# Second accumulator joins z: all adds on VectorE, TensorE only transposing, ScalarE summing values and squares of every second round

## The chip, the cores and the metric

One core of one Trainium2 chip runs the whole program. The metric is the device time of one execution in microseconds (us); the figure for a kernel is the median of its runs. Beside it stands one execution taken by the hardware profiler, whose trace is read here.

## The reference

A small graph network in two layers; the second one matters here. With `x` the output of the first layer (50000 nodes, 128 features) and `agg` the edge features summed onto their source nodes:

```python
agg = jax.ops.segment_sum(edge_attr, src, num_segments=x.shape[0])
h = jnp.concatenate([x, agg], axis=1)
h = _bn(jax.nn.silu(h @ W1 + b1), g1, be1)
h = _bn(jax.nn.silu(h @ W2 + b2), g2, be2)
return h @ W3 + b3
```

`_bn` normalises every feature by its mean and variance over all 50000 nodes, so these two numbers per feature have to be complete before the product with `W2` can start.

## The kernel before

The nodes are worked on in rounds of 1024: 128 partitions by 8 rows ("chunks" of 128 nodes). There are 48 full rounds and a tail. Two rounds make a step: `par` 0 and `par` 1 of step n, n from 0 to 23, and step 24 holds the tail alone. The program has stages A and B (first layer, first half of the second, with all gathers and scatters), C, F and G; every engine has its own in-order instruction list, and semaphores with the names in brackets (`transposed`, `added`, `silu`, `stats`) tie them together. SyncE (SP) issues the loads, in order.

When stage C begins, z holds `x @ W1a` transposed (features on partitions, nodes along the row, 1024 columns a round), most rounds in the SBUF tile `zT`, some in DRAM (`z_dram`), from where SP fetches them one after another; and `acc2`, in DRAM, holds what the edges add, nodes on partitions. Stage C does, for each round:

- SP loads 512 KB of `acc2` into one of four buffers (`xin` and `res`, two halves each, L568). A buffer is loaded again as soon as TensorE is done with it (`reload_c` waits for `transposed`). Between these loads SP also issues the fetches (`fetch`, L743), the late loads of z (L731) and two stores to `zz_dram` (L737, `store_z`, which waits for `silu` and `stats` of its round).
- TensorE (`round_c`) puts the round's sum into PSUM, where there are four places of two banks (`ps4[odd][par]`). For chunks 5 to 7 it brings z in with an identity product (L1703) and adds the chunks of `acc2` to it (L1706); chunks 0 to 4 it only transposes (L1709). A place is free again when the round two steps back was added and went through Silu (`added`, `silu`).
- VectorE (`add_c`, L1489) adds chunks 0 to 4 to z in place.
- ScalarE (`silu_c`) applies Silu to chunks 5 to 7 from PSUM (L1119) and to chunks 0 to 4 in place (L1123).
- VectorE takes the mean and variance of each half round with two BN_STATS (`count_batch`, L1478), one round late: after the add of (n, 0) those of (n-1, 1), after the add of (n, 1) those of (n, 0). Twice (`gather_stats`) it folds the entries so far into one with BN_AGGR (L1504), at the end (`fold`, L1519) into the final mean and variance.

`walk_c` walks the 25 steps in the same order on every engine: written out where the place of z changes, in loops elsewhere.

Of the kernel before, what the change touches and what calls it, by code (L numbers as in the profile page):

```python
# [34 lines left out]
def gnn_layers(nc, x, src, dst, edge_attr, WlT, WrT, W1, b1, g1, be1, W2, b2, g2, be2, W3, b3, out):  # L35
# [44 lines left out]
    DVE_C = 5  # L80
    assert ROWS <= DVE_C < CHUNKS
# [50 lines left out]
    with ctx:  # L132
# [102 lines left out]
        bn = sb("bn", [P, 2, 8])  # L235

# [54 lines left out]
        s_set = sem("eps_then_zeros_then_names_set")  # L291
# [80 lines left out]
        def split_c(tail):  # L372

            if tail:
                return [(slice(0, ROWS), NODE_TAIL), (slice(ROWS, DVE_C), NODE_TAIL)], \
                    (slice(DVE_C, CHUNKS), NODE_TAIL)
            return [(slice(0, DVE_C), P)], (slice(DVE_C, CHUNKS), P)

# [74 lines left out]
        def returned(i, par, tail, fetched):  # L453

            if fetched:
                return s_fetched, 16 * (2 * (i - KEPT) + par + 1)
            return late(i, par, tail, 1) if type(i) is int and i >= KEPT_LATER else None

# [506 lines left out]
        def _(act):  # L965
# [202 lines left out]
        def _(dve):  # L1168
# [303 lines left out]
            def count_batch(ph, n, i, par, tail, place=z_later):  # L1472

                dve.wait_ge(*this(ph["silu"], par, n))
                for half in range(2):
                    p = NODE_TAIL if tail else P
                    c = slice(half * ROWS, (half + 1) * ROWS)
                    ins = nc.vector.bn_stats(bst[:, bass.ds((2 * i + par) * 2 + half, 1), :]  # L1478
                                             .rearrange("p a s -> p (a s)"), place(i, par)[:, c, 0:p])
                ins.then_inc(ph["stats"][par], 1)  # L1480

            def add_c(n, i, half, odd, par, tail, fetched):
# [4 lines left out]
                for c, p in split_c(tail)[0]:  # L1487
# [3 lines left out]
                if par:  # L1491
                    count_batch(C, n, i, 0, False)
                elif type(n) is not int:
                    count_batch(C, n - 1, i - 1, 1, False)
                elif n > 0:
                    count_batch(C, n - 1, iteration_c(n - 1), 1, False)

            def gather_stats(k, first, end, stats, *counted):
# [3 lines left out]
                for par in range(2):  # L1502
                    dve.wait_ge(*this(stats, par, counted[par]))
                link(nc.vector.bn_aggr(bn[:, k, 0:2], bst[:, first:end, :].rearrange("p a s -> p (a s)")))  # L1504
                entry = bst[:, end - 1, :].rearrange("p (h s) -> p h s", s=3)
                nc.vector.memset(entry[:, :, 0], n / 2)
# [279 lines left out]
```

## Time and profile before

| what | value |
|---|---|
| median of 3 runs | 1412.17 us (1407.15 to 1416.75) |
| the profiled execution | 1405.86 us, of which the span is 1403.5 us |
| first `acc2` load of stage C issued | 1058.62 us |
| first product of stage F | 1184.45 us |

The span runs from the first to the last instruction that the profile shows; the profiled execution took 2.4 us more than its span. Times of the trace count from the start of the span. Engines are PE (TensorE; PEld its weight loads), DVE (VectorE), ACT (ScalarE), POOL (GpSimd) and SP; a "q" behind a name means the engine's queue of DMA issues.

### The profile page before, as it was taken

What the parts mean: (1) busy time and instruction counts of PE and PEld (TensorE: products, weight loads), DVE (VectorE), ACT (ScalarE), POOL (GpSimd) and SP (SyncE); (2) the same over time, 40 slices, a digit from 0 to 9 for tenths busy, and PEclk for the clock granted to TensorE, in tenths of its full rate; (3) what the DMA queues carried; (4) which work ended last, traced back from release to release, by engine and by line L of the source; (5) the groups of instructions that cost most, each with busy time, mean ns of one, the idle gap of its engine ahead of it and who ended that gap; (6) DMA issues with size and microseconds to landing.
All of it is one profiled execution on the core that took longest, in us unless ns stands there. A gap on an engine that the chain in (4) does not pass through costs nothing.

```text
span 1403.5 us, 22736 instructions
## 1 busy us (share of the span) xinstructions
PE 1043.6 (74%) x5520; PEld 747.4 (53%) x5520; DVE 1069.5 (76%) x4684; ACT 856.9 (61%) x1688; POOL 879.3 (63%) x625
## 2 busy tenths in 40 slices
PE   0227777777766666666988898988878889999876
PEld 0125555555544545454655565555546766447775
DVE  2428888888876766766999999998865878788766
ACT  1227677776765566543787777777774546668710
POOL 7778888888888888876677777777770000002543
PEclk9969999999998898887999999999989999999999
DMA  9988888877766666667899999989978985215999
GB/s 330 371 298 209 218 216 226 206 163 160 169 153 154 132 140 155 139 145 169 215 237 221 255 234 231 232 226 251 220 183 287 369 310 181 90 60 225 418 418 371
DMA packets 184862, 315.37 MB, mean 225 GB/s; under 512 B 21905, under 2 KB 73527, under 8 KB 184771
## 3 DMA queue, kind: packets, MB, share of 16 engines
q1 hardware_dynamic: 116602, 266.54, 55.0%
q0 software_dynamic: 62720, 38.57, 22.8%
q10 hardware_dynamic: 5448, 9.29, 1.9%
q8 instruction: 27, 0.44, 0.1%
q14 instruction: 65, 0.52, 0.1%
HBM read 163.49 MB, written 150.84 MB: 224 GB/s over the span
## 4 chain that ended last, share of the span: by engine, by line
POOL 36%; DMA 27%; issue 14%; PE 12%; SPq 4%; DVE 3%; ACTq 1%; ACT 1%; POOLq 0%; DVEq 0%
POOL acc L898 21%; POOL acc L918 9%; DMA acc<-zT,target_b 8%; POOL xin L876 6%; DMA acc<-tabs,target_b 6%; PE ps L1739 6%; DMA zT<-x_dram 5%; SPq L617 3%; DMA xin<-acc 2%; DMA acc<-bst 2%; PE ps L1703 1%; PE ps L1706 1%; DMA res<-acc 1%; PE ps L1749 1%; PE ps L1709 1%
## 5 line engine op out<-in xcount | busy, mean ns | idle before, releaser
L1600 PE MATMUL ps<-zT 128*128 128x512 f32 (+5 forms) x784 | 270.2, 495 | 135.6 <-ACT zT L1037 125.6
L898 POOL DMA_INDIRECT acc<-zT,tabs x196 | 316.1, 1613 | 67.2 <-issue 61.9
L1600 PEld LDWEIGHTS ps<-zT 128*128 128x128 f32 (+1 forms) x784 | 162.5, 214 | 266.3 <-issue 141.7
L1353 DVE BATCH_NORM_STATS2 zT<-zT 128x6 f32<-128x128 f32 (+1 forms) x384 | 78.9, 279 | 167.4 <-DMA zT<-in_x_dram 167.4
L918 POOL DMA_INDIRECT acc<-zT,target_b x100 | 156.4, 1564 | 49.5 <-issue 23.1
L918 POOL DMA_INDIRECT acc<-tabs,target_b x96 | 150.7, 1569 | 55.3 <-issue 25.8
L876 POOL DMA_INDIRECT xin<-in_x_dram,tabs x140 | 141.2, 1009 | 42.6 <-issue 41.8
L1592 PE MATMUL ps<-ident,zT 128*128 128x128 f32 (+1 forms) x784 | 112.0, 289 | 43.3 <-ACT zT L989 43.3
L1633 PE MATMUL ps<-wr,hT 128*128 128x128 f32 (+1 forms) x784 | 101.7, 286 | 32.7 <-DVE zT L1344 32.7
L1592 PEld LDWEIGHTS ps<-ident,zT 128*128 128x128 f32 (+1 forms) x784 | 93.2, 150 | 56.8 <-ACT zT L989 54.1
L1478 DVE BATCH_NORM_STATS2 bst<-zT (+1 forms) x168 | 107.2, 682 | 18.5 <-ACT zT L1140 17.3
L1633 PEld LDWEIGHTS ps<-wr,hT 128*128 128x128 f32 (+1 forms) x784 | 98.4, 200 | 39.5 <-issue 36.7
L997 ACT ACTIVATE hT<-ps 128x1024 f32<-128x1024 f32 (+1 forms) x100 | 99.6, 999 | 25.7 <-PE ps L1592 25.7
L989 ACT ACTIVATE zT<-zT 128x128 f32<-128x128 f32 (+1 forms) x288 | 115.3, 479 | 0.0
L1749 PE MATMUL ps<-w,zT 128*128 128x128 f32 x768 | 96.9, 283 | 21.8 <-DVE zT L1556 20.5
L955 POOL TENSOR_TENSOR zT<-zT,b3b 128x1024 f32 (+1 forms) x21 | 50.6, 2411 | 99.0 <-DMA zT<-x_dram 99.0
L1262 DVE SCALAR_TENSOR_TENSOR zT<-ps,src_tab,zT 128x128 f32<-128x128 f32 (+1 forms) x196 | 95.6, 543 | 21.6 <-PE ps L1645 21.3
L1749 PEld LDWEIGHTS ps<-w,zT 128*128 128x128 f32 x768 | 91.0, 196 | 28.3 <-issue 24.4
L1676 PE MATMUL ps<-hT,w1a 128*128 128x512 f32 (+1 forms) x196 | 96.2, 614 | 3.6 <-ACT hT L997 3.6
L1262 DVE SCALAR_TENSOR_TENSOR zT<-zT 128x128 f32<-128x128 f32 (+1 forms) x196 | 96.6, 549 | 1.7
L1004 ACT ACTIVATE zT<-ps 128x512 f32<-128x512 f32 (+1 forms) x98 | 57.8, 590 | 64.7 <-PE ps L1600 57.5
L982 ACT ACTIVATE zT<-zT,eps 128x12 f32<-128x12 f32 x98 | 29.5, 301 | 109.8 <-DVE zT L1373 95.1
(201 smaller groups left out, 2283.7 us busy)
## 6 DMA issues: line engine op xcount, KB each, us to landing
acc<-bst SPq DMA_DIRECT2D x12, 2112.0 KB, 20.5
acc<-bst SPq DMA_DIRECT2D x48, 528.0 KB
zT<-in_x_dram SPq DMA_DIRECT2D x48, 512.0 KB, 6.5
zT<-acc SPq DMA_DIRECT2D x48, 512.0 KB, 4.5
zT<-x_dram SPq DMA_DIRECT2D x42, 512.0 KB, 9.8
out_dram<-zT SPq DMA_DIRECT2D x42, 512.0 KB, 10.5
zT<-row_dram SPq DMA_DIRECT2D x49, 256.0 KB, 5.7
zT<-in_edge_attr_dram SPq DMA_DIRECT2D x48, 256.0 KB
```

The lines of the kernel that those rows point to most:

```text
L876: pool.indirect_dma_start(row_ring[:, k % RING, j, :], None, x, bass.IndirectOffsetOnAxis(ap=icol[:, c:c + 1], axis=0)).then_inc(s_ring[k ...
L898: pool.indirect_dma_start(acc1, bass.IndirectOffsetOnAxis(ap=target_a[:, k, j:j + 1], axis=0), v[:, j, :], None, compute_op=ALU.add).then_ ...
L918: pool.indirect_dma_start(acc2, bass.IndirectOffsetOnAxis(ap=target_b[:, k, j:j + 1], axis=0), vrow_b[k % RING][:, j, :], None, compute_op ...
L989: ins = nc.scalar.activation(to[0:p, c, :], t[0:p, c, :], ACT.Identity, bias=nm[0:p, par, k:k + 1], scale=rs[0:p, par, k:k + 1])
L997: ins = nc.scalar.activation(hT[:, par, c, 0:p], psR[:, c, 0:p], ACT.Relu)
L1262: ins = nc.vector.scalar_tensor_tensor(same[0:p, par, at:at + j + 1, 0:p], row[0:p, 0:j + 1, 0:p], columns_of(ph, i, par)[0:p, 0, j:j + 1] ...
L1478: ins = nc.vector.bn_stats(bst[:, bass.ds((2 * i + par) * 2 + half, 1), :] .rearrange("p a s -> p (a s)"), place(i, par)[:, c, 0:p])
L1592: ins = nc.tensor.transpose(ps_t[:, c, 0:p], t[0:p, c, :], ident[0:p, 0:p])
L1600: ins = nc.tensor.matmul(psA[:, 0:j + 1, 0:p], t[0:p, j, :], same[0:p, par, at:at + j + 1, 0:p], start=(j == ROWS - 1), stop=(j == 0))
L1633: ins = nc.tensor.matmul(psQ[0:q, c, :], hT[:, par, c, 0:q], wr[:, :], start=True, stop=True)
L1676: ins = nc.tensor.matmul(psQ[:, c, 0:q], w1a[:, :], hT[:, par, c, 0:q], start=True, stop=True)
L1749: ins = nc.tensor.matmul(ps2[par][0:q, c, :], g_place(i, par)[:, c, 0:q], w3[:, :], start=True, stop=True)
```

## The change

TensorE now transposes all eight chunks of a round and neither reads z nor waits for it. VectorE adds the whole round (1024 columns) to z. ScalarE applies Silu to the whole round in one instruction. For rounds with `par` 1 of steps 0 to 22, VectorE takes no statistics: the Silu of ScalarE also writes the sum of its results, and one step later, behind the Silu of (n+1, 0), a Square instruction writes the sum of the squares (about a shift, the mean of round (0, 0)); its full output goes into the PSUM place of the same round and is not used. `stats` of `par` 1 is raised by this Square, and TensorE waits for it before it reuses a place of `par` 1. At the end VectorE turns the sums into one statistics entry (`take_over_sums`). The statistics table of stage C has 53 entries in place of 98.

```diff
-    DVE_C = 5
+    COUNTED_C = IT - 1
...
             def silu_c(n, i, half, odd, par, tail, fetched):
                 act.wait_ge(*this(C["added"], par, n))
-                act.wait_ge(*this(C["transposed"], par, n))
-                c, p = split_c(tail)[1]
-                nc.scalar.activation(z_later(i, par)[:, c, 0:p], ps4[odd][par][:, c, 0:p], ACT.Silu,
-                                     bias=vecs[:, 0:1])
-                for c, p in split_c(tail)[0]:
-                    t = z_later(i, par)[:, c, 0:p]
-                    ins = nc.scalar.activation(t, t, ACT.Silu, bias=vecs[:, 0:1])
-                ins.then_inc(C["silu"][par], 1)
+                t = z_later(i, par)
+                if summed_by_act(n, par):
+                    nc.scalar.activation(t, t, ACT.Silu, bias=vecs[:, 0:1], accum_out=sums_c[:, 0, bass.ds(n, 1)])\
+                        .then_inc(C["silu"][1], 1)
+                else:
+                    for c, p in pieces(tail):
+                        ins = nc.scalar.activation(t[:, c, 0:p], t[:, c, 0:p], ACT.Silu, bias=vecs[:, 0:1])
+                    ins.then_inc(C["silu"][par], 1)
+                if par == 0 and (type(n) is not int or 0 < n <= COUNTED_C):
+                    square_c(n - 1, i - 1 if type(n) is not int else iteration_c(n - 1), 1 - odd)
+
+            def square_c(n, i, odd):
+
+                act.wait_ge(*this(C["silu"], 1, n))
+                if type(n) is int and n == 0:
+                    act.wait_ge(s_set, 7)
+                nc.scalar.activation(ps4[odd][1], z_later(i, 1), ACT.Square, bias=shift_c,
+                                     accum_out=sums_c[:, 1, bass.ds(n, 1)]).then_inc(C["stats"][1], 1)
...
             def add_c(n, i, half, odd, par, tail, fetched):
...
-                for c, p in split_c(tail)[0]:
+                for c, p in pieces(tail):
...
                 if par:
                     count_batch(C, n, i, 0, False)
-                elif type(n) is not int:
-                    count_batch(C, n - 1, i - 1, 1, False)
-                elif n > 0:
-                    count_batch(C, n - 1, iteration_c(n - 1), 1, False)
+                    if type(n) is int and n == 0:
+                        dve.wait_ge(*this(C["stats"], 0, 0))
+                        link(nc.vector.bn_aggr(first_c, bst[:, 0:2, :].rearrange("p a s -> p (a s)")))
+                        nc.vector.tensor_scalar(shift_c, first_c[:, 0:1], -1.0, None, ALU.mult).then_inc(s_set, 1)
...
+            def take_over_sums():
+
+                n = COUNTED_C * ROWS * 2 * P
+                dve.wait_ge(*this(C["stats"], 1, COUNTED_C - 1))
+                link(nc.vector.tensor_reduce(totals_c, sums_c, mybir.AxisListType.X, ALU.add))
+                link(nc.vector.tensor_scalar(means_c, totals_c, 1.0 / n, None, ALU.mult))
+                link(nc.vector.tensor_tensor(away_c, means_c[:, 0:1], shift_c, ALU.add))
+                link(nc.vector.scalar_tensor_tensor(var_c, away_c, away_c, means_c[:, 1:2], ALU.mult, ALU.subtract))
+                enter(bst[:, 2 * (IT + 1) + 2, :], n, means_c[:, 0:1], var_c, -n / 2)
...
-            stats_c, stats_f = (40, 80), (44, 72)
+            stats_c, stats_f = (20, 40), (44, 72)
...
+            take_over_sums()
+            count_batch(C, IT - 1, iteration_c(IT - 1), 1, False)
             count_batch(C, IT, IT, 0, True)
...
             def round_c(n, i, half, odd, par, tail, fetched):
...
                 if type(n) is not int or n >= 2:
                     pe.wait_ge(C["added"][par], n - 1)
-                    pe.wait_ge(C["silu"][par], n - 1)
-                if returned(i, par, tail, fetched):
-                    pe.wait_ge(*returned(i, par, tail, fetched))
+                    if par:
+                        pe.wait_ge(C["stats"][1], n - 1)
                 rows_c = acc2_place(n, odd, par)
-                c, p = split_c(tail)[1]
-                nc.tensor.matmul(ps4[odd][par][:, c, 0:p], ident[:, :], z_later(i, par)[:, c, 0:p],
-                                 start=True, stop=False)
-                for k in range(DVE_C, CHUNKS):
-                    nc.tensor.matmul(ps4[odd][par][:, k, 0:p], rows_c[0:p, k, :], ident[0:p, 0:p], start=False,
-                                     stop=(k == CHUNKS - 1))
-                for k, q in chunk_parts(tail)[:DVE_C]:
+                for k, q in chunk_parts(tail):
                     ins = nc.tensor.transpose(ps4[odd][par][:, k, 0:q], rows_c[0:q, k, :], ident[0:q, 0:q])
                 ins.then_inc(C["transposed"][par], 1)
...
-            pe.wait_ge(*this(C["silu"], 1, IT - 2))
+            pe.wait_ge(*this(C["stats"], 1, COUNTED_C - 1))
             pe.wait_ge(*this(C["added"], 1, IT - 2))
             run_on(2, 6)
```

ScalarE, in the written-out steps 11 and 12 (before, then after; line numbers are each kernel's own). `vecs` holds the bias of Silu, `alone` the shift, `src_tab` the sums; z of step 11 lies in `hT`:

```order
L1119 ACTIVATE hT<-ps,vecs 128x384
L1123 ACTIVATE hT<-hT,vecs 128x640
L1119 ACTIVATE hT<-ps,vecs 128x384
L1123 ACTIVATE hT<-hT,vecs 128x640
L1119 ACTIVATE zT<-ps,vecs 128x384
```

```order
L1128 ACTIVATE hT<-hT,vecs 128x1024
L1138 ACTIVATE ps,src_tab<-zT,alone 128x1024
L1124 ACTIVATE hT,src_tab<-hT,vecs 128x1024
L1128 ACTIVATE zT<-zT,vecs 128x1024
L1138 ACTIVATE ps,src_tab<-hT,alone 128x1024
L1124 ACTIVATE zT,src_tab<-zT,vecs 128x1024
```

Of four instructions a step (384 and 640 columns, twice) three of 1024 columns each remain, in the order Silu of (n, 0), Square of (n-1, 1), Silu of (n, 1), and no table load stands between them.

VectorE, from the last `gather_stats` of the stage (before) and from the adds of step 23 (after) up to the final fold. `res` holds z of step 23, `tabs` that of the tail, `count` the totals:

```order
L1504 BN_AGGR bn<-bst 128x2
L1506 MEMSET bst 128x2
L1507 COPY bst<-bn 128x2
L1508 TENSOR_SCALAR bst<-bn 128x2
L1489 TENSOR_TENSOR res<-ps,res 128x640
L1478 BN_STATS bst<-zT 128x6 x2
L1489 TENSOR_TENSOR res<-ps,res 128x640
L1478 BN_STATS bst<-res 128x6 x2
L1489 TENSOR_TENSOR tabs<-ps,tabs 128x4x106
L1489 TENSOR_TENSOR tabs<-ps,tabs 128x106
L1478 BN_STATS bst<-res 128x6 x2
L1478 BN_STATS bst<-tabs 128x6 x2
```

```order
L1505 TENSOR_TENSOR res<-ps,res 128x1024 x2
L1494 BN_STATS bst<-res 128x6 x2
L1505 TENSOR_TENSOR tabs<-ps,tabs 128x4x106 x2
L1534 TENSOR_REDUCE count<-src_tab 128x2
L1535 TENSOR_SCALAR count<-count 128x2
L1536 TENSOR_TENSOR count<-count,alone 128x1
L1537 SCALAR_TENSOR_TENSOR count<-count 128x1
L1517 MEMSET bst 128x2
L1518 COPY bst<-count 128x2
L1519 TENSOR_SCALAR bst<-count 128x2
L1494 BN_STATS bst<-res 128x6 x2
L1494 BN_STATS bst<-tabs 128x6 x2
```

The two adds of a step now stand next to each other, one pair of BN_STATS of the two is gone, and seven small instructions stand ahead of the last four BN_STATS.

## Rows read from the trace of the kernel before

**Rows 1.** The page: busy time of each engine, share of the span, instructions
```profile
PE 1043.6 (74%) x5520; PEld 747.4 (53%) x5520; DVE 1069.5 (76%) x4684; ACT 856.9 (61%) x1688; POOL 879.3 (63%) x625
```

**Rows 2.** The chain that ended last, 1050 to 1200: start us, us, what
```profile
1088.28 7.27 DMA xin<-acc
...
1140.62 8.51 DMA res<-acc
...
1168.12 4.49 DMA res<-z_dram
```

**Rows 3.** Windows of 4 us: busy us by engine (x instructions), TensorE clock, DMA share, GB/s
```profile
1072.00:1076.00 4.00, 4.00 (x31) 3.47 (x31) 4.00 (x8) 2.59 (x4) 0.00 (x0) 1.00 1.00 394
...
1108.00:1112.00 4.00, 4.00 (x31) 3.47 (x30) 4.00 (x7) 2.62 (x5) 0.00 (x0) 1.00 0.89 295
...
1144.00:1148.00 4.00, 1.27 (x12) 1.03 (x10) 3.67 (x6) 2.68 (x5) 0.00 (x0) 1.00 0.96 328
```

**Rows 4.** Timeline around 1128, undisturbed: start us, us, engine, line, instruction [idle before]
```profile
1127.11 0.81 DVE L1489 TENSOR_TENSOR zT<-ps,zT 128x640 f32 x1
...
1127.29 0.71 PE L1709 MATMUL ps<-ident,res 128*128 128x128 f32 x5
...
1127.84 1.28 DVE L1478 BATCH_NORM_STATS2 bst<-zT  x2
...
1128.06 0.58 ACT L1119 ACTIVATE zT<-ps,vecs 128x384 f32 x1 [0.60 <-DVE zT L1489]
...
1128.54 0.82 ACT L1123 ACTIVATE zT<-zT,vecs  x1
1129.03 0.81 DVE L1489 TENSOR_TENSOR zT<-ps,zT 128x640 f32 x1
...
1129.15 0.71 PE L1709 MATMUL ps<-ident,res 128*128 128x128 f32 x5
```

**Rows 5.** Timeline around a late load, 1149 to 1153, same columns
```profile
1149.18 0.91 PE L1703 MATMUL ps<-zT,ident 128*128 128x384 f32 x2 [3.91 <-DMA res<-acc]
...
1150.75 1.27 PE L1709 MATMUL ps<-ident,res 128*128 128x128 f32 x5
...
1152.06 0.82 DVE L1489 TENSOR_TENSOR zT<-ps,zT 128x640 f32<-128x640 f32 x1 [4.38 <-PE ps L1709]
```

**Rows 6.** Waits of VectorE and TensorE, 1063 to 1186: us in total, times, longest
```profile
DVE zT L1489 <- PE ps L1709: 33.4, 11, 18.2
...
PE ps L1703 <- DMA xin<-acc: 7.7, 6, 2.3
PE ps L1703 <- DMA res<-acc: 7.4, 3, 3.9
```

**Rows 7.** Groups by line and form, VectorE and ScalarE: count | busy us, mean ns | idle before
```profile
L1556 DVE TENSOR_TENSOR zT<-zT,ps 128x1024 f32 x40 | 48.6, 1221 | 24.3 <-POOL zT L955 21.9
...
L1504 DVE BATCH_NORM_AGGREGATE bn<-bst 128x2 f32<-128x240 f32 x1 | 1.2, 1239 | 0.0
...
L1262 DVE DVE_READ_ACCUMULATOR zT<-zT 128x1 f32 x192 | 15.7, 82 | 0.0
...
L1508 DVE TENSOR_SCALAR bst<-bn 128x2 f32<-128x2 f32 x4 | 0.6, 162 | 0.0
...
L1123 ACT ACTIVATE zT<-zT,vecs 128x640 f32<-128x640 f32 x14 | 11.4, 818 | 0.0
...
L1123 ACT ACTIVATE tabs<-tabs,vecs 128x424 f32<-128x424 f32 x1 | 0.6, 638 | 0.0
...
L1126 ACT ACT_TABLE_LOAD x1 | 1.3, 1283 | 1.0 <-ACT hT L1081 1.0
...
L1126 ACT ACTIVATE warm<-eps 128x1 f32<-128x1 f32 x1 | 0.2, 203 | 0.0
```

**Rows 8.** DMA issues, 1050 to 1200: issues, KB each, median us to landing
```profile
res<-acc SPq DMA_DIRECT2D x24, 512.0 KB, 5.2
xin<-acc SPq DMA_DIRECT2D x24, 512.0 KB, 5.8
```

More of the change, by code:

```diff
@@ L79, in gnn_layers @@
     MID_C = 11
-    DVE_C = 5
-    assert ROWS <= DVE_C < CHUNKS
+    COUNTED_C = IT - 1
+    assert COUNTED_C % 2 == 1 and COUNTED_C > MID_C + 2
     PRE = 14
@@ L235, in gnn_layers @@
         bn = sb("bn", [P, 2, 8])
+        sums_c = src_tab[:, :, :, :].rearrange("p r k j -> p (r k j)")[:, 0:2 * COUNTED_C]\
+            .rearrange("p (k n) -> p k n", k=2)
+        first_c = more[:, 0, :]
+        shift_c = alone[:, 0, 0:1]
+        means_c = count[:, 0, 0:2]
+        away_c = count[:, 0, 2:3]
+        var_c = count[:, 0, 3:4]
+        totals_c = count[:, 1, 0:2]
         ps = ctx.enter_context(nc.psum_tensor("ps", [P, 8, 512], fp32))
@@ L457, in returned, with summed_by_act @@
             return late(i, par, tail, 1) if type(i) is int and i >= KEPT_LATER else None
+        def summed_by_act(n, par):
+            return par == 1 and (type(n) is not int or n < COUNTED_C)
         def acc2_place(n, odd, par):
@@ L1477, in count_batch @@
                     c = slice(half * ROWS, (half + 1) * ROWS)
-                    ins = nc.vector.bn_stats(bst[:, bass.ds((2 * i + par) * 2 + half, 1), :]
-                                             .rearrange("p a s -> p (a s)"), place(i, par)[:, c, 0:p])
+                    e = (2 * i + par) * 2 + half if ph is F else 2 * (IT + 1) + half if par else 2 * i + half
+                    ins = nc.vector.bn_stats(bst[:, bass.ds(e, 1), :].rearrange("p a s -> p (a s)"),
+                                             place(i, par)[:, c, 0:p])
                 ins.then_inc(ph["stats"][par], 1)
@@ L1498, in gather_stats, with enter @@
+            def enter(entry, n, mean, spread, weight):
+                halves = entry.rearrange("p (h s) -> p h s", s=3)
+                nc.vector.memset(halves[:, :, 0], n / 2)
+                nc.vector.tensor_copy(halves[:, :, 1], mean.broadcast_to([P, 2]))
+                link(nc.vector.tensor_scalar(halves[:, :, 2], spread.broadcast_to([P, 2]), weight, None, ALU.mult))
             def gather_stats(k, first, end, stats, *counted):
                 n = end * (ROWS * P)
-                for par in range(2):
+                for par in range(len(counted)):
@@ L1503, in gather_stats @@
                     dve.wait_ge(*this(stats, par, counted[par]))
                 link(nc.vector.bn_aggr(bn[:, k, 0:2], bst[:, first:end, :].rearrange("p a s -> p (a s)")))
-                entry = bst[:, end - 1, :].rearrange("p (h s) -> p h s", s=3)
-                nc.vector.memset(entry[:, :, 0], n / 2)
-                nc.vector.tensor_copy(entry[:, :, 1], bn[:, k, 0:1].broadcast_to([P, 2]))
-                link(nc.vector.tensor_scalar(entry[:, :, 2], bn[:, k, 1:2].broadcast_to([P, 2]), n / 2, None, ALU.mult))
@@ L1510, in _ @@
-            stats_c, stats_f = (40, 80), (44, 72)
+                enter(bst[:, end - 1, :], n, bn[:, k, 0:1], bn[:, k, 1:2], n / 2)
+            def take_over_sums():
[6 more added lines that the diff above has]
+                enter(bst[:, 2 * (IT + 1) + 2, :], n, means_c[:, 0:1], var_c, -n / 2)
@@ L1511, in _ @@
+            stats_c, stats_f = (20, 40), (44, 72)
+            entries = (2 * (IT + 1) + 3, 2 * (RF + 1))
             walk_c(dve, add_c, lambda k: gather_stats(0, stats_c[0] - 1 if k else 0, stats_c[k], C["stats"],
-                                                        *((22, 21) if k else (12, 11))))
+                                                        22 if k else 12))
+            take_over_sums()
+            count_batch(C, IT - 1, iteration_c(IT - 1), 1, False)
             count_batch(C, IT, IT, 0, True)
@@ L1518, in fold @@
                 dve.wait_ge(*this(sems, 0, IT))
-                nc.vector.bn_aggr(bn[:, k, 0:2], bst[:, first:, :].rearrange("p a s -> p (a s)")).then_inc(s_bn[k], 1)
+                nc.vector.bn_aggr(bn[:, k, 0:2], bst[:, first:entries[k], :].rearrange("p a s -> p (a s)")).then_inc(s_bn[k], 1)
                 dve.wait_ge(s_bn[k], 2)
@@ L1692, in round_c @@
             def round_c(n, i, half, odd, par, tail, fetched):
-                if not tail:
+                if tail:
+                    pe.wait_ge(*late(i, par, tail, 1))
+                else:
                     pe.wait_ge(acc2_loaded[odd][par], 16 * (half + 1))
```

7 lines of the change are left out of this document (1 added, 6 removed).

## The prediction

> **What bounds the kernel now.** I read the page first: VectorE and TensorE are each busy for about three quarters of the span [rows 1], which says little, since the change touches one stage of some 126 us, from the first `acc2` load at 1058.62 to the first product of stage F at 1184.45. So I took the chain of waits in that stretch, then windows of 4 us, then the timeline.
>
> The chain goes back and forth between loads and TensorE [rows 2]: three of its pieces there are loads of 7.27, 8.51 and 4.49 us. The windows show two kinds of stretch [rows 3]. In 14 of the 20 windows from 1072 to 1152 the DMA share is 0.95 or more (1072:1076 is the first of them, 1144:1148 the last). In the others, as 1108:1112, VectorE and TensorE are busy the whole time while the DMA share is 0.89 and the rate 295 GB/s, against 394 in the first window: there the engines hold the loads back.
>
> Where nothing is late, one round takes [rows 4]: on VectorE 1129.03 - 1127.11 = 1.92 us (add to first BN_STATS 0.73, the two BN_STATS 1.19), on TensorE 1129.15 - 1127.29 = 1.86 us. A step (two rounds) is 3.84 us, set by VectorE with TensorE just below it. ScalarE has 0.60 us of idle time in each round and bounds nothing. Where a load is late, as at 1149.18, TensorE waits 3.91 us, and VectorE's next add starts 2.88 us after the load has landed, at the lower clock [rows 5]. In all VectorE waits 33.4 us for TensorE; without the wait at the stage's start (18.2) that is 15.2 us in ten waits, and TensorE waits 15.1 us for the two kinds of `acc2` loads [rows 6].
>
> **The change part by part.**
>
> VectorE, steady. An add of 1024 columns from PSUM takes 1.22 us [rows 7] (stage G has that very form). A step then holds two adds and one pair of BN_STATS. Taken by themselves they need 2 x 1.14 + 1.19 = 3.47 us (an add overlaps its successor by 0.81 - 0.73 = 0.08 [rows 4]). But the BN_STATS of (n, 0) stand one add behind the Silu that they wait for. ScalarE starts 0.14 us after an add ends (1128.06 against 1127.11 + 0.81 [rows 4]). A Silu of 1024 columns is not in the trace; from 818 ns for 640 columns and 638 for 424 [rows 7] it is 818 + 384 x 0.833 = 1138 ns. So a step is 0.14 + 1.14 + 1.19 + 1.22 = 3.69 us, 0.15 less than before, with ScalarE's latency inside. Bounds: 3.47 if that wait is hidden, 3.84 if it grows. Over 23 steps: -3.4 us (-8.5 to 0).
>
> ScalarE, steady. Per step it gets Silu, Square, Silu of 1024 columns. I take Square at the Silu's 1.14. Two of them write a sum. What that adds, r each, no ScalarE row shows. Below, r is 0. Above, the nearest rows are VectorE's read of an accumulator, 82 ns, and ScalarE's own smallest instruction, 203 ns [rows 7]. With 0.10 of overlap (1128.06 + 0.58 - 1128.54 [rows 4]) everywhere the step is 3.12 + 2r, with overlap after the plain Silu alone 3.32 + 2r. I take r = 0.08, the nearer kind of instruction: 3.28 to 3.48, below 3.69 and hidden. At r = 0.203 it is at most 3.73, level with VectorE.
>
> TensorE. The identity products and the accumulating ones go; eight transposes stay. Five took 0.71 us at the full clock [rows 4] and 1.27 at the lower one [rows 5], so eight take at most 1.14 and 2.03. Steadily this is under VectorE's 1.85 a round and worth nothing. Behind a late load it is: the add can start about 0.8 us sooner (2.88 - 2.03), or 0.7 at the full clock (1.86 - 1.14). Ten waits make at most -7.5 us.
>
> Loads. The two gains, -10.9 us together, come only if the loads come sooner too. They are issued sooner, since a buffer is free 0.7 us sooner, but in 14 of 20 windows the transfers were already at their share of 0.95 or more. I count the rest, 0.3 x 10.9 = -3.3 us (0 to -10.9). The last five steps, after 1152, are not of that kind: -0.7 us. The first add of the stage waits for one TensorE round at the lower clock: -0.8 us.
>
> End of the stage. `take_over_sums` puts seven small instructions on VectorE, 0.16 us each [rows 7] and some 0.03 between: +1.3. ScalarE's Silu of the tail, two instructions of 0.64 [rows 7], runs beside them and was waited for at that place before. The BN_AGGR over 40 entries took 1.24 us [rows 7]; over half as many I take 0.6 less, the first inside the loads' stretch, the second near the end. Z of step 23 is now waited for by VectorE and not by TensorE, whose round no longer follows the 4.49 us load [rows 2], but VectorE had BN_AGGR to do there. I take -0.7 for that. Sum 0, from -1 to +1.5. The one-off shift in step 0 costs two small instructions while the first loads are awaited: nothing, or 0.5 if they are not late.
>
> Sum: -3.3 - 0.7 - 0.8 + 0 = -4.8, so -5 us. The profiled execution (1405.86 us) becomes 1400.9. It lay 6.3 us under the median of the runs, which reach from 5.0 under to 4.6 over their median; against the median, 1412.17, the forecast is 1407.
>
> **Rivals.**
>
> *All of it comes.* If the transfers keep up at the 394 GB/s of 1072:1076 [rows 3], both gains count in full: -10.9 - 0.7 - 0.8 - 1 = -13.4, that is 1399; with the steady step at 3.47 some 5 us lower still. For it: six windows well under that rate. Against: the loads also have to share with ten fetches of z.
>
> *The loads hide it.* VectorE is faster between late loads and waits longer for the next: 0 to -1.5, 1411. For it: the share of 0.95.
>
> *The Square takes the loads' head start (slower).* A place of `par` 1 was free when Silu (n-2, 1) was done, about 1.44 us after that round's add (1128.54 + 0.82 - 1127.92 [rows 4]). Now it is free behind Silu (n-1, 0) and Square (n-2, 1): 0.14 + 1.14 + 1.14 = 2.4 us after the next round's add, which is 1.92 us later. TensorE is therefore released 2.9 us later, its round is 0.7 shorter, and the buffer's next load is issued 2.2 us later. From issue to need stay 2 x 3.69 - 1.14 = 6.2 us. The medians of 5.2 and 5.8 us [rows 8] fit, the 7.27 and 8.51 of the chain [rows 2] don't, by 1.1 and 2.3. If a load in 12 of the 24 steps (ten fetches, two stores) is late by their mean, 1.7, that is +20 - 5 = +15: 1427. It outweighs the gain from three such loads on (5 / 1.7). Against it: a load that is late frees ScalarE, so the Square is done before the next one lands.
>
> *TensorE's clock.* It was at 1.00 in the windows of rows 3, with TensorE busy throughout or, in 1144:1148, for 1.27 of 4 us, and then after the wait five transposes took 1.27 us [rows 5], the lower of two levels (1.2 GHz, not 2.4). With eight transposes in 1.85 us it is idle more often. If it stays low, a step needs up to 2 x 2.03 = 4.06: 0.22 x 24 = +5, 1417. The Trainium skill has this rule (TensorE: Matmul & The Clock Gate, "Part 1: The HAM clock gate"): the low clock is the resting state and only a busy engine is given the high one. By that rule this rival would be the forecast; the window 1144:1148, at 1.00 with a third of it busy, speaks against it.
>
> *ScalarE becomes the bound.* From r = 0.26 on ((3.84 - 3.32) / 2) a step is longer than before; at 0.3 it is 3.92: 0.08 x 23 = +1.8, less 1.5 at the ends, 1412.
>
> *Table loads.* If Silu and Square lay in different tables, each step would take two loads of 1.28 us [rows 7]: 22 x 2 x 1.28 = +56, 1468. The instruction order shows none between them. The Trainium skill (ScalarE: Activation LUTs, "Table sets: the hidden batching unit") says that functions of one set need no switch, so that order is what would count.
>
> **How the numbers follow.** Forecast 0.45, all of it 0.17, loads hide it 0.18, Square slower 0.09, clock 0.06, ScalarE 0.04, tables 0.01. A measurement of this kernel can tell about 1% (14 us) from no change. Faster by that: the upper half of "all of it" and a little of the forecast's scatter, 0.12. Slower: Square, tables and a part of the clock, less where the Square costs only a few us, 0.09. Within: 0.79. The range goes from "all of it" with the runs' scatter (1399 - 5 = 1394) up past the clock rival to the point where the Square costs some 13 us (1407 + 13 = 1420); above lies about 0.07, below about 0.08.
>
> **What would show it.** Right: VectorE's period in undisturbed loop steps 3.6 to 3.75 us, its waits for TensorE shorter but not gone, loads still on the chain, DMA share at 0.95 for most of 1072 to 1145, stage F starting about 5 us sooner. Wrong: a step over 3.84 with ScalarE busy all the time (r), five transposes at 1.27 us in most of the stage (clock), TensorE waiting for ScalarE's Square and then for loads (head start), or stage F more than 12 us sooner (the loads were no limit).

## The result and the profile after

| | median | runs |
|---|---|---|
| before | 1410.42 us (1401.53 to 1416.75) | 22 |
| after | 1404.87 us (1395.88 to 1411.59) | 22 |

The ratio is 0.9963, 95% interval 0.9946 to 0.9981: some 5 us faster (5.5 by the medians, 5.2 by the ratio, 2.7 to 7.6 by its interval, as shares of 1410). The forecast was -5, to 1407, from a median of before that now lies 1.8 us lower. So the size was right. The mechanism was only in part the one summed up.

The profiled execution of after has a span of 1404.5 us, no shorter than before's, because stages A and B took 5.5 us longer in it (first `acc2` load at 1064.12). In the fourteen profiled executions told of here that start lies anywhere from 1057 to 1072, whatever the kernel, so below I compare the stage itself. It is cut in three: first load to first add, first add to the add of (23, 0), and from there to the first product of stage F.

| execution | start | middle | end | stage |
|---|---|---|---|---|
| before | 7.87 | 108.45 | 9.51 | 125.83 |
| after | 5.58 | 103.38 | 12.39 | 121.35 |
| after, a second one | 5.41 | 102.87 | 11.98 | 120.26 |

The middle as one window, of before and then of after: bounds, length, busy us of PE, PEld, DVE, ACT and POOL (x instructions), granted clock, DMA share, GB/s.

```profile
1066.49:1174.94 108.45, 92.88 (x599) 77.09 (x599) 91.28 (x145) 59.66 (x92) 0.00 (x0) 0.96 0.90 318
```

```profile
1069.70:1173.08 103.38, 59.97 (x380) 53.13 (x381) 85.15 (x103) 77.61 (x113) 0.00 (x0) 0.83 0.96 345
```

TensorE lost a third of its work, VectorE 6 us, ScalarE gained 18, the transfers run at 345 instead of 318 GB/s, and the granted clock fell from 0.96 to 0.83. VectorE's work fell by 6.13 us and the middle by 5.07: its idle time grew, from 17.17 to 18.23 us.

Cut into its 23 steps (from the first add of a step to that of the next), the middle shows where the time went. In the ten steps (without 12 and 22) in which VectorE of the kernel before waited for TensorE, it fell from 54.11 to 49.41 us (49.39 in the second execution of after), in the two steps that hold a BN_AGGR, 12 and 22, from 12.06 to 10.49 (10.28); in the other eleven it rose from 42.27 to 43.48 (43.21).

The chain from 1050 to 1200 [rows 2] still goes through loads; one of them:

```profile
1126.21 7.13 DMA xin<-acc
```

Windows of 4 us [rows 3]:

```profile
1072.00:1076.00 4.00, 3.28 (x24) 2.58 (x24) 3.93 (x7) 1.62 (x4) 0.00 (x0) 1.00 1.03 401
...
1108.00:1112.00 4.00, 4.00 (x22) 3.57 (x20) 2.88 (x4) 2.92 (x6) 0.00 (x0) 0.57 0.95 342
...
1144.00:1148.00 4.00, 0.47 (x5) 0.23 (x3) 3.10 (x4) 3.67 (x7) 0.00 (x0) 0.72 1.02 277
1148.00:1152.00 4.00, 2.21 (x11) 2.21 (x12) 0.20 (x1) 0.14 (x2) 0.00 (x0) 0.50 0.91 337
```

The stretch at 1108 (step 9 in both), where before the engines held the loads back (0.89, 295 GB/s), now has a DMA share of 0.95. TensorE's clock there is 0.57, where it was 1.00.

The undisturbed step in the loops [rows 4] (start us, us, engine, line, instruction [idle before]):

```profile
1164.14 1.06 PE L1737 MATMUL ps<-ident,xin 128*128 128x128 f32 x8 [2.68 <-ACT ps L1138]
1164.21 2.48 DVE L1505 TENSOR_TENSOR zT<-ps,zT 128x1024 f32 x2
...
1165.57 1.15 ACT L1128 ACTIVATE zT<-zT,vecs  x1 [0.44 <-DVE zT L1505]
...
1166.63 1.10 ACT L1138 ACTIVATE ps<-zT,alone 128x1024 f32 x1
1166.87 1.29 DVE L1494 BATCH_NORM_STATS2 bst<-zT  x2 [0.17 <-ACT zT L1128]
...
1167.76 1.14 ACT L1124 ACTIVATE zT<-zT,vecs  x1
...
1168.07 1.21 DVE L1505 TENSOR_TENSOR zT<-ps,zT 128x1024 f32 x1
```

From the first add of a step to that of the next: 1168.07 - 1164.21 = 3.86 us, against 3.84 before and 3.69 in the forecast. The Silu starts 0.14 us after the first add ends (1165.57 against 1164.21 + 1.22), the BN_STATS 0.15 us after the Silu ends (1166.87 against 1165.57 + 1.15). With both handoffs: 0.14 + 1.15 + 0.15 + 1.20 + 1.22 = 3.86.

That holds for the steps that run in loops (5 to 10, 13 to 16, 19 to 22). The steps that are written out hand over faster; step 1:

```profile
1074.48 2.35 DVE L1505 TENSOR_TENSOR zT<-ps,zT 128x1024 f32<-128x1024 f32 x2
...
1075.73 1.15 ACT L1128 ACTIVATE zT<-zT,vecs 128x1024 f32<-128x1024 f32 x1 [1.51 <-DVE zT L1505]
...
1076.91 1.29 DVE L1494 BATCH_NORM_STATS2 bst<-zT 128x6 f32<-128x512 f32 x2
...
1078.12 2.37 DVE L1505 TENSOR_TENSOR zT<-ps,zT 128x1024 f32<-128x1024 f32 x2
```

The Silu starts 0.03 us after the add ends (1075.73 against 1074.48 + 1.22), the BN_STATS 0.03 us after the Silu, and the step takes 3.64 us. Why the loops hand over more slowly, no run looks into.

The step with the second BN_AGGR, before and then after:

```profile
1172.67 1.27 DVE L1504 BATCH_NORM_AGGREGATE bn<-bst 128x2 f32<-128x246 f32 x1
...
1174.94 0.82 DVE L1489 TENSOR_TENSOR res<-ps,res 128x640 f32<-128x640 f32 x1 [0.72 <-DVE bst L1508]
```

```profile
1172.04 0.72 DVE L1527 BATCH_NORM_AGGREGATE bn<-bst 128x2 f32<-128x126 f32 x1
...
1173.08 2.36 DVE L1505 TENSOR_TENSOR res<-ps,res 128x1024 f32<-128x1024 f32 x2
```

The BN_AGGR over about half as many entries takes 0.55 us less, and the 0.72 us of idle time ahead of the add of (23, 0) are gone. (The add before waited for TensorE's round behind the load of z, which ended at 1174.84.) The step takes 5.01 us instead of 6.22.

The late load at the place of [rows 5]:

```profile
1149.79 3.30 PE L1737 MATMUL ps<-ident,res 128*128 128x128 f32 x16 [5.32 <-DMA res<-acc]
1151.80 1.23 DVE L1505 TENSOR_TENSOR zT<-ps,zT 128x1024 f32<-128x1024 f32 x1 [4.61 <-PE ps L1737]
```

The add starts 2.01 us after the load has landed, not 2.88. Waits of TensorE and VectorE, 1063 to 1186 [rows 6]: us in total, times, longest.

```profile
PE ps L1737 <- ACT ps L1138: 24.0, 13, 3.5
PE ps L1737 <- DMA xin<-acc: 11.7, 9, 3.7
PE ps L1737 <- DMA res<-acc: 7.7, 4, 5.3
...
DVE zT L1505 <- PE ps L1737: 28.1, 11, 15.0
DVE bst L1494 <- ACT zT L1128: 2.5, 10, 0.3
```

TensorE now waits most for the Square, and 19.4 us instead of 15.1 for loads; without the first wait VectorE waits 13.1 us for TensorE instead of 15.2 (14.0 instead of 15.9 with the rows of `hT`), and 2.5 us for its own Silu. Groups of the stage [rows 7] (count | busy us, mean ns | idle before):

```profile
L1505 DVE TENSOR_TENSOR zT<-ps,zT 128x1024 f32 x28 | 33.6, 1218 | 7.5 <-PE ps L1737 6.7 <-DVE bst L1519 0.3 <-issue 0.2
...
L1128 ACT ACTIVATE zT<-zT,vecs x14 | 16.1, 1148 | 13.9 <-DVE zT L1505 13.9
...
L1138 ACT ACTIVATE ps<-zT,alone 128x1024 f32 x14 | 15.4, 1098 | 0.0
...
L1138 ACT ACTIVATION_READ_ACCUMULATOR ps<-zT,alone x14 | 2.6, 186 | 0.0
...
L1561 DVE TENSOR_TENSOR bn<-vecs,bn 128x1 f32<-128x1 f32 x1 | 2.2, 2193 | 0.0
```

Landing medians [rows 8] hardly moved:

```profile
res<-acc SPq DMA_DIRECT2D x24, 512.0 KB, 5.6
xin<-acc SPq DMA_DIRECT2D x24, 512.0 KB, 5.8
```

### The profile page after: what moved, and what is told of

Read it like the earlier page. It is cut to its first block, busy times and chain, and to the rows that moved or that the text cites. A ratio compares the mean times of both kernels' runs of the same rounds, so it can differ in the third digit from the quotient of the medians.

```text
span 1404.5 us, 22052 instructions
## 1 busy us (share of the span) xinstructions
PE 1008.5 (72%) x5275; PEld 719.6 (51%) x5275; DVE 1076.3 (77%) x4647; ACT 875.1 (62%) x1708; POOL 880.3 (63%) x625
## 4 chain that ended last, share of the span: by engine, by line
POOL 41%; DMA 24%; issue 16%; PE 10%; DVE 5%; ACT 2%; SPq 1%; DVEq 0%; POOLq 0%; ACTq 0%
POOL acc L903 22%; POOL acc L923 8%; DMA acc<-zT,target_b 8%; POOL xin L881 7%; DMA acc<-tabs,target_b 6%; PE ps L1767 6%; DMA zT<-x_dram 4%; POOL zT L889 4%; DMA zT<-z_dram 2%; DMA xin<-acc 2%; PE ps L1777 2%; PE ps L1737 1%; DMA acc<-zT,tabs 1%; DVE zT L1585 1%; DVE zT L1589 1%
## 5 line engine op out<-in xcount | busy, mean ns | idle before, releaser
L1633 PE MATMUL ps<-zT 128*128 128x512 f32 (+5 forms) x784 | 273.2, 498 | 143.5 <-ACT zT L1042 128.8
L1777 PE MATMUL ps<-w,zT 128*128 128x128 f32 x768 | 93.1, 278 | 25.6 <-DVE zT L1589 24.8
L1777 PEld LDWEIGHTS ps<-w,zT 128*128 128x128 f32 x768 | 88.1, 192 | 31.3 <-issue 26.9
L1494 DVE BATCH_NORM_STATS2 bst<-zT (+1 forms) x126 | 80.6, 684 | 21.4 <-ACT zT L1155 17.3
```

The costliest lines, as they stand in the source:

```text
L1633: ins = nc.tensor.matmul(psA[:, 0:j + 1, 0:p], t[0:p, j, :], same[0:p, par, at:at + j + 1, 0:p], start=(j == ROWS - 1), stop=(j == 0))
L1777: ins = nc.tensor.matmul(ps2[par][0:q, c, :], g_place(i, par)[:, c, 0:q], w3[:, :], start=True, stop=True)
```

## The experiments

The question: the undisturbed step did not get shorter, so where do 5 us come from? Every median stands beside runs of the kernel before on the same chip. The columns behind the ratio are read from one profiled execution each; two executions of one kernel differ in the middle by 0.5 (after) and 2.6 us (both), so a difference of 2 or 3 us there tells little by itself. The stage in each profiled execution:

| kernel | ratio of times (95%) | start | middle | end | stage |
|---|---|---|---|---|---|
| statistics later | 0.9959 (0.9934 to 0.9984) | 6.37 | 100.76 | 12.67 | 119.80 |
| Square aside | 0.9954 (0.9933 to 0.9974) | 5.92 | 101.17 | 11.08 | 118.17 |
| both | 0.9934 (0.9911 to 0.9957) | 6.96 | 100.29 | 11.83 | 119.08 |
| both, again | 0.9940 (0.9913 to 0.9966) | 5.84 | 102.92 | 12.22 | 120.98 |
| after, again | 0.9960 (0.9936 to 0.9983) | 5.41 | 102.87 | 11.98 | 120.26 |
| adds alone | 1.0015 (0.9992 to 1.0038) | 5.63 | 109.68 | 10.50 | 125.81 |
| sums alone | 1.0014 (0.9990 to 1.0038) | 7.06 | 111.51 | 11.02 | 129.59 |
| first steps alone | 0.9988 (0.9961 to 1.0016) | 4.91 | 113.14 | 9.52 | 127.57 |
| twelve transposes | 0.9999 (0.9975 to 1.0024) | 6.74 | 106.16 | 12.46 | 125.36 |
| before, half loads | 0.9914 (0.9879 to 0.9949) | 8.15 | 93.63 | 9.51 | 111.29 |
| after, half loads | 0.9877 (0.9836 to 0.9917) | 3.95 | 94.86 | 10.43 | 109.24 |
| both, half loads | 0.9835 (0.9788 to 0.9882) | 3.84 | 86.29 | 13.53 | 103.66 |

**Statistics one add later.** The BN_STATS of (n, 0) move behind the next step's first add.

```diff
-                if par:
+                if par == 0 and (type(n) is not int or n > 1):
+                    count_batch(C, n - 1, i - 1 if type(n) is not int else iteration_c(n - 1), 0, False)
+                if par and type(n) is int and n == 0:
                     count_batch(C, n, i, 0, False)
```

> VectorE takes the BN_STATS of (n, 0) one add later, after the add of (n+1, 0); all else as in the changed kernel. Handoff theory (in the changed kernel an undisturbed step of 3.85 us is add, 0.14, Silu 1.15, 0.14, two BN_STATS 1.20, add 1.22, with VectorE waiting for its own Silu): the step falls to about 3.5 us, VectorE's recorded waits for Silu (2.5 us) vanish, and about ten undisturbed steps give 3 to 4 us, a ratio to the kernel before of 0.994. Load theory (the acc2 loads set the stage's length whatever the step is): the step falls too, but VectorE's waits for TensorE grow by as much, and the ratio stays at that of the changed kernel, 0.996 to 0.997.

Measured: 1404.6 us, 0.9959. The ten waits of BN_STATS for Silu are gone, and the undisturbed step in a loop falls to 1162.88 - 1159.43 = 3.45 us:

```profile
1159.43 2.34 DVE L1505 TENSOR_TENSOR zT<-ps,zT 128x1024 f32 x2
...
1162.88 2.33 DVE L1505 TENSOR_TENSOR zT<-ps,zT 128x1024 f32 x2
```

So the handoffs do set that step in the change. But VectorE's waits for TensorE in the middle grow from 14.0 to 18.5 us, and the time is that of after, as the load theory has it. With whole loads the handoff alone does not limit the stage.

**Square's output aside.** It goes to SBUF as fp16, over tables no longer needed, so that TensorE waits for the add alone.

```diff
-                nc.scalar.activation(ps4[odd][1], z_later(i, 1), ACT.Square, bias=shift_c,
+                nc.scalar.activation(squares, z_later(i, 1), ACT.Square, bias=shift_c,
...
-                    if par:
-                        pe.wait_ge(C["stats"][1], n - 1)
```

> The Square writes its unused output as fp16 into SBUF (over tables that are no longer needed) and not into the PSUM place, so TensorE waits for the add alone. Head-start theory (the Square holds TensorE back and so the next acc2 load, by about 2 us): TensorE's waits for ScalarE (24 us in the changed kernel) vanish, acc2 loads are issued about 2 us earlier against the adds, VectorE's waits for TensorE in the stage (14 us without the first) fall to about 8, and the run is 4 to 6 us faster than the changed kernel, a ratio of about 0.992 to 0.993. Load theory: the transfers were at their rate already, VectorE's waits stay within 2 us of 14, ratio 0.995 to 0.997.

Measured: 1404.1 us, 0.9954. TensorE's waits from 1055 to 1186:

```profile
PE ps L1737 <- DMA xin<-acc: 29.0, 17, 6.5
PE ps L1737 <- DMA res<-acc: 10.9, 10, 4.8
```

The 24.0 us behind the Square are gone and those behind loads grew from 19.4 to 39.9. The place that TensorE now gets earlier is empty earlier, nothing more: this hold cost little.

**Both.**

> Both edits: late BN_STATS and the Square's output aside. Handoff and head start together: step 3.5 us and few waits, ratio about 0.989 to 0.990. Load theory: whatever the engines gain goes into waits for loads, ratio 0.995 to 0.997. If only the late steps (after the fetches of z, with the DMA share under 0.9) gain, 5 x 0.35 = 1.8 us, ratio 0.994 to 0.995.

Measured: 1400.7 us, 0.9934.

**Adds and transposes alone.** TensorE's transposes and VectorE's adds as in the change; BN_STATS for all rounds as before, no sums on ScalarE. Some of the lines that differ from the changed kernel:

```diff
-                if par == 0 and (type(n) is not int or 0 < n <= COUNTED_C):
-                    square_c(n - 1, i - 1 if type(n) is not int else iteration_c(n - 1), 1 - odd)
...
+                elif type(n) is not int:
+                    count_batch(C, n - 1, i - 1, 1, False)
```

> Only the first half of the change: VectorE adds all chunks, TensorE only transposes, one Silu a round; VectorE takes BN_STATS of every round as before, nothing is summed on ScalarE. A step on VectorE is 2 x 1.14 + 2 x 1.20 = 4.68 us, 0.84 over the kernel before. If the engines set the stage: 23 x 0.84 = 19 us, less the load waits that this hides (up to 14), so 5 to 19 us slower than the kernel before, ratio 1.004 to 1.013. If the loads set its length up to the end of the fetches, only the late five steps and a part of the rest show: 4 to 6 us slower, ratio 1.003 to 1.004.

Measured: 1413.2 us, 1.0015, stage 125.81 as before. VectorE, undisturbed and then its waits from 1055 to 1186:

```profile
1150.50 1.21 DVE L1485 TENSOR_TENSOR zT<-ps,zT 128x1024 f32 x1
1151.63 1.27 DVE L1474 BATCH_NORM_STATS2 bst<-zT  x2
...
1152.82 1.21 DVE L1485 TENSOR_TENSOR zT<-ps,zT 128x1024 f32<-128x1024 f32 x1
```

```profile
DVE zT L1485 <- PE ps L1698: 20.0, 2, 19.6
```

A round takes 2.32 us, a step 4.64, and after the first add VectorE never has to wait more than 0.4 us for TensorE. With 0.8 us a step more than before the stage is as long as before: VectorE is busy for 108.64 of the 109.68 us of the middle, and the loads' lateness is hidden behind it.

**Sums alone.** ScalarE sums as in the change, but VectorE adds five chunks, and TensorE makes the identity products of three.

```diff
-                for c, p in pieces(tail):
+                for c, p in split_c(tail)[0]:
...
+                nc.tensor.matmul(ps4[odd][par][:, c, 0:p], ident[:, :], z_later(i, par)[:, c, 0:p],
+                                 start=True, stop=False)
```

> Only the second half of the change: sums and squares on ScalarE for every second round, with chunks 5 to 7 added by TensorE and five chunks by VectorE as in the kernel before (the Square still writes into the PSUM place). VectorE's own work in a step is 0.73 x 2 + 1.19 = 2.65 us, TensorE's 2 x 1.86 = 3.72, which then sets the undisturbed step: 0.12 less than before, 3 us at most over 23 steps. After a late load the add starts as late as before (2.9 us), but VectorE then has 1.2 us a step to catch up. If catching up is what matters: as fast as the changed kernel or faster, ratio 0.994 to 0.996. If TensorE's shorter round is what the gain comes from: ratio 0.998 to 1.001.

Measured: 1413.6 us, 1.0014. VectorE's own work is the lightest of all here (66.41 us busy in the middle), and it waits for TensorE:

```profile
DVE zT L1516 <- PE ps L1756: 59.0, 30, 17.8
```

Neither half of the change shows a gain alone: TensorE's short round doesn't without VectorE's lighter work, nor the lighter work without the short round.

**Half of every load.** In three kernels (before, after, and the one with both edits) each load of `acc2` brings the first half of its bytes only; the second half of the sum is left out of the computation.

```diff
-                load_nodes(acc2_place(n, odd, par), acc2_v, 2 * i + par, tail,
-                           late_loaded[-1] if tail else acc2_loaded[odd][par])
...
+                    sp.dma_start(acc2_place(n, odd, par).rearrange("p j d -> p (j d)")[:, 0:GROUP],
+                                 acc2_v[0][2 * i + par][:, 0:GROUP]).then_inc(acc2_loaded[odd][par], 16)
```

> The kernel before, with half of every acc2 load (chunks 0 to 3, 256 KB a round; chunks 4 to 7 keep what the buffer held, so that part of the sum is left out). 12.6 MB less for the stage. If loads are what makes TensorE late: its waits for acc2 loads (15.1 us) almost vanish, VectorE runs at 3.84 us a step, and the stage (first acc2 load to first product of F, 125.8 us) falls to about 24 x 3.84 + 3 (BN_AGGR) + 6 (start) + 9 (end) = 110, ratio 0.989. If something else makes TensorE late (the order of SP's issues, TensorE's own clock), it stays above 120.

> The changed kernel with half of every acc2 load, as above (the same part is left out). Handoff theory: with loads out of the way every step is the 3.85 us of the chain add, Silu, BN_STATS, add, so the changed kernel loses its lead: stage about 24 x 3.85 + 2 + 5 + 10 = 109, within 2 us of the kernel before with half loads. If a step of the changed kernel can be as short as VectorE's own work (3.48), the stage is about 100 and 8 us or more shorter than that of the kernel before with half loads.

> Late BN_STATS and the Square's output aside, with half of every acc2 load (the same part left out). Handoff theory: 24 x 3.5 + 2 + 5 + 10 = 101, some 8 us shorter than the other two with half loads. If ScalarE is the next bound (three instructions of 1024 columns and two reads of the accumulator, 1.05 + 1.13 + 1.13 = 3.3 us without waits), the same, since that is below 3.5.

Measured: 1396.4 (7 runs), 1393.7 and 1388.1 us (4 runs each). The middle as one window, of before and of after with half loads:

```profile
1074.14:1167.77 93.63, 87.69 (x600) 73.84 (x599) 90.53 (x144) 59.64 (x92) 0.00 (x0) 1.00 0.74 245
```

```profile
1072.86:1167.72 94.86, 58.01 (x374) 51.16 (x375) 84.48 (x103) 77.50 (x113) 0.00 (x0) 0.84 0.74 245
```

With a DMA share of 0.74 the middle takes 93.63 us before and 94.86 after: where loads are mostly in time, the change gains nothing there. The times themselves, 0.9914 and 0.9877, have intervals that overlap.

The missing handoff is not all of that. In after VectorE waits 2.5 us for its Silu, but 6.6 us for TensorE, against 2.4 before. Five steps without a late load, 3.9 to 4.4 us long, hold 3.4 us of these waits; in step 3 TensorE, released by the Square, runs its transposes at the lower clock:

```profile
1084.92 1.21 DVE L1508 TENSOR_TENSOR hT<-ps,hT 128x1024 f32<-128x1024 f32 x1
1084.95 1.94 PE L1740 MATMUL ps<-ident,xin 128*128 128x128 f32 x8 [0.69 <-ACT ps L1141]
...
1086.93 1.23 DVE L1508 TENSOR_TENSOR hT<-ps,hT 128x1024 f32<-128x1024 f32 x1 [0.80 <-PE ps L1740]
```

```profile
1084.00:1088.00 4.00, 3.31 (x17) 3.08 (x16) 3.20 (x4) 3.78 (x6) 0.00 (x0) 0.50 0.74 256
```

With whole loads the middle is 108.45 and 103.38 (102.87). So whole loads cost 108.45 - 93.63 = 14.8 us before, and 103.38 - 94.86 = 8.5 after. In the third kernel, where neither the handoff nor the Square's hold is left, the middle is 86.29: there the two edits are worth 8.6 us (5.6 over the stage, whose end is longer), of which whole loads leave 0 to 3 (100.29 and 102.92 against 103.38 and 102.87).

**First steps alone.** The kernel before, with the adds and transposes of the change in steps 0 and 1 only.

```diff
+            return type(n) is int and n < 2
...
-                for c, p in split_c(tail)[0]:
+                for c, p in pieces(tail) if whole(n) else split_c(tail)[0]:
```

> The kernel before, with one part of the change in steps 0 and 1 alone: there TensorE only transposes, VectorE adds all 1024 columns and ScalarE applies one Silu to the round; all later steps, and all statistics, as before. Theory (the change gains at the stage's start because TensorE's first round after its idle time is short, and that gain lasts): first load to first add 5.6 us as in the changed kernel and not 7.9, and of these 2.3 us some 1 to 2 are left at the first product of stage F; the time falls to some 1408 to 1409.5 (ratio 0.9985 to 0.9995). Rival (the loads decide the later steps anyway, so a head start of VectorE is lost at the next late load): first add sooner, stage of 125.8 us as before, ratio 1.000.

Measured: 1411.2 us, 0.9988 (0.9961 to 1.0016): it can't be told from before, nor from the theory's 0.9985. In this profile the first add comes 4.91 us after the first load, and the stage is not shorter (127.57). Nothing shows that the head start survives; the question stays open.

**The change again, and both edits again,** side by side.

> The changed kernel itself, beside the kernel of the next run on one chip. Every theory: 0.995 to 0.998 of the time before, some 1404 to 1406 us.

> The changed kernel with both edits: the statistics of par 0 one add later, and Square's output aside in SBUF. Theory (each handoff between VectorE and ScalarE that is taken away, and each hold on TensorE, is worth something as long as the loads leave room): again 2 to 5 us below the changed kernel, ratio to before 0.991 to 0.995. Rival (the loads are the limit and the earlier difference was noise): the same as the changed kernel, 0.995 to 0.998.

Measured: 1406.0 us (0.9960) and 1403.2 us (0.9940). The kernel with both edits was below the change in both comparisons, by 4.2 and 2.9 us, with intervals that overlap each time. It beats the kernel before; that it beats the change is likely, not shown.

**Twelve transposes.** The changed kernel, with four of a round's eight transposes made twice.

```diff
-                for k, q in chunk_parts(tail):
+                for k, q in chunk_parts(tail)[:4] + chunk_parts(tail):
```

> The changed kernel, with chunks 0 to 3 of each round transposed twice into the same place: TensorE has twelve transposes a round, by the 1.14 us of eight some 1.7 us at the full clock and 3.0 us at the lower one, about what a round of the kernel before took (1.86, and 2.88 behind a late load). VectorE and ScalarE are as in the changed kernel. Theory (the gain comes from TensorE's shorter round behind late loads): first load to first add some 7 us again, TensorE's restart some 3 us, and most of the gain gone: 1409 to 1411.5 us, ratio 0.999 to 1.001. Rival (it comes from VectorE's own work of 3.48 us a step, 0.36 less than before, with which it catches up behind a late load): first add later by 1 us, else as the changed kernel, 1405 to 1407 us, ratio 0.995 to 0.998. In between: both have a share.

Measured: 1408.6 us, 0.9999 (0.9975 to 1.0024): no gain is left to see, with VectorE and ScalarE as in the change. The middle, then VectorE's first wait of a step with the Square's hold before it, then its waits in all:

```profile
1064.00:1170.16 106.16, 72.32 (x565) 67.26 (x564) 84.88 (x102) 77.73 (x113) 0.00 (x0) 0.94 0.94 331
```

```profile
1146.36 4.51 PE L1737 MATMUL ps<-ident,res 128*128 128x128 f32 x24 [4.71 <-DMA res<-acc]
1148.65 1.22 DVE L1505 TENSOR_TENSOR zT<-ps,zT 128x1024 f32<-128x1024 f32 x1 [4.54 <-PE ps L1737]
...
1160.87 1.50 PE L1737 MATMUL ps<-ident,xin 128*128 128x128 f32 x12 [1.04 <-ACT ps L1138]
...
1162.64 1.22 DVE L1505 TENSOR_TENSOR zT<-ps,zT 128x1024 f32 x1 [0.32 <-PE ps L1737]
1166.68 1.23 DVE L1505 TENSOR_TENSOR zT<-ps,zT 128x1024 f32 x1 [0.48 <-PE ps L1737]
```

```profile
DVE zT L1505 <- PE ps L1737: 32.8, 18, 16.5
DVE hT L1505 <- PE ps L1737: 3.0, 3, 2.2
```

So the gain hangs on TensorE's short round, as it hangs on VectorE's lighter work (adds alone). Some of the gain may be left: the interval reaches down to 0.9975, and this middle is 2.3 us shorter than before's. Three places can feel the longer round. Behind late loads the add starts later (below); in undisturbed steps TensorE, released by the Square, is now 0.2 to 0.5 us late for VectorE's add, and the last step shown takes 1166.68 - 1162.64 = 4.04 us; and the buffers come free later, so the next loads are issued later. How much of the 2.8 us in the middle belongs to each, this run doesn't separate.

The restarts themselves, read from the timelines: from TensorE's start on a load that it had waited for to VectorE's next add, at the six places behind the start where VectorE then waited for TensorE. In before and after these are the same six loads (by buffer and order, from 1077.68 to 1149.18 before and from 1080.55 to 1149.79 after). After has a seventh, 1155.85 to 1158.02, behind a load that was 0.43 us late, where before shows none; its 2.17 us are in no sum. The fourth place of the twelve transposes is behind another load than in the other two.

| kernel | us each | sum |
|---|---|---|
| before | 2.16, 2.30, 2.31, 2.17, 3.07, 2.88 | 14.9 |
| after | 1.74, 2.13, 1.51, 2.01, 2.13, 2.01 | 11.5 |
| twelve transposes | 2.76, 1.69, 1.69, 2.99, 1.69, 2.29 | 13.1 |

## Why the prediction came out right in size

**Steady step: wrong.** The step of the sum that failed is "0.14 + 1.14 + 1.19 + 1.22 = 3.69". It counts the handoff from VectorE to ScalarE and leaves out the one back, 0.15 us; with it the step in a loop is 3.86 and no gain is left. In the written-out steps both handoffs take 0.03 us and the step 3.64, better than forecast, but the 0.14 had been read in a loop. In all, the eleven steps without a wait for TensorE before got 1.2 us longer (0.9 in the second execution), because TensorE is late in some of them now (step 19: 1.08 us), not 0.15 us each shorter. The instructions themselves were right: add 1218 ns for 1221, Silu 1148 for 1138, Square 1098 for 1140. In the loops the round trip between VectorE and ScalarE, and not VectorE's own work (3.45 with the statistics later), sets the undisturbed step.

**TensorE sooner behind late loads: right, but not alone.** Forecast: 0.7 to 0.8 us at ten waits, -7.5, of which 0.3 counted. Found: six restarts shorter by 14.9 - 11.5 = 3.4 us in all, 0.56 each, and the ten steps with these waits shorter by 4.7 us. Without VectorE's lighter work the short round gained nothing (adds alone), so the gain belongs to both; no run divides the 4.7 us between them. Nor was the share of 0.3 tested by itself: VectorE's waits for TensorE in the middle fell by 1.9 us only.

**Luck in the sum.** Two errors offset each other: no steady gain, more in the steps behind late loads. So the total of -5 is in part luck.

**First add.** Forecast -0.8; first load to first add became 2.3 us shorter. In after the first load had landed while TensorE was still busy with products of the identity that `run_on` places ahead of stage C and whose results are not used, and the transposes ran at the full clock: the add followed 1.08 us after their start (1068.62 to 1069.70), before 2.74 (1063.75 to 1066.49, clock 0.64 from 1064 to 1068). In the second execution of after TensorE waited for that load too, and the add followed 1.69 us after its start. So some 1.1 to 1.7 us are the shorter round; the rest is that the first load was there sooner (from its issue to TensorE's start 5.13 us before, 4.50 and 3.72 after). What of this lasts was not settled.

**End.** Forecast 0, from -1 to +1.5. Its gains, the shorter BN_AGGR and the wait for z of step 23, lie ahead of the add of (23, 0), in the middle: 1.21 us in step 22, for 1.3 in the forecast. Behind that add the end grew from 9.51 to 12.39 us, but 2.03 of that is one instruction of one column, L1561, which took 2.19 us instead of 0.16. Without it +0.85, for the +1.3 of the forecast. Both together: -0.4, inside the bounds.

**ScalarE's sums.** r = 0.08 was taken. The read of the accumulator is an instruction of its own, 186 ns, that overlaps the next: from Square to Silu 1167.76 - 1166.63 = 1.13 us, against 1165.57 to 1166.63 = 1.06 without one, so by its own duration (1.10) the Square lost 0.03 us to it where the plain Silu (1.15) won 0.09 by overlap: r is 0.12. That is far from the rival's 0.26, and ScalarE has 0.44 us idle in the step above. Table loads stand ahead of the stage's first Silu and behind its last, none between.

**Square takes the loads' head start.** The mechanism is there, 24.0 us of TensorE's waits, and with whole loads it cost little, as its counter-argument said: taken away, the waits become waits for loads.

**TensorE's clock.** Between forecast and rival. The granted clock of the middle fell from 0.96 to 0.83, with TensorE busy for 60 instead of 93 us, and over the 3 us from their starts after's six restarts had 0.50 to 0.62, where 1.2 GHz is 0.5. In before four of six were at 1.00, two at 0.70 and 0.71. So a restart gained 0.56 us and not 0.8. The undisturbed steps shown lost nothing by it, but the round that follows a restart was 0.5 to 0.6 us late for VectorE in four steps, and with half loads undisturbed steps at the lower clock took up to 4.37 us, more than the rival's 4.06. The Trainium skill (TensorE: Matmul & The Clock Gate, "Part 1: The HAM clock gate") has the low clock as the resting state that a less busy engine falls back to; the trace agrees in direction, 0.96 to 0.83, and the twelve transposes, at 0.94, do too.

**All of it, and loads hide it.** Half loads put numbers to both, from one execution each: of 14.8 us that whole loads cost, the change took back 6.3. The prediction's reading that in the windows under 0.95 VectorE and TensorE are busy the whole time holds for two of the six (1080:1084 and 1108:1112); at 1148:1152 VectorE is idle throughout. So the engines held the loads back in less of the stage than it says.

## What to carry to other kernels

When work on two engines forms a loop within a step, add every handoff in it, there and back: 0.15 us was the whole steady gain in the loops here. A shorter restart of the engine that waits for late loads can pay where the steady step doesn't, but only if no other engine then fills the room: each half of this change alone gained nothing. To tell a limit by loads from a limit by engines, run both kernels with half the bytes, and then still look at what the engines wait for. And cut a stage into its steps before giving a remainder to a mechanism: here 1.6 us of 5.1 lay in two steps with a shorter BN_AGGR.

## What was not expected

- The sum that ScalarE writes shows as its own instruction of 186 ns, 23 for Silu and 23 for Square, and costs 0.12 us a time, since most of it lies beside its successor.
- A transfer share of 0.95 in most windows was not the end: over the middle the share rose from 0.90 to 0.96 and the rate from 318 to 345 GB/s.
- One instruction of a single column on VectorE, in the chain of `fold`, took 2.19 us (L1561) and in the second execution of after 1.78 (L1556), where its like take 0.16. Before shows none. No run looks into the cause.
